# Mean subtraction by centred constants in the first attention's combination of two streams

### Which function is being tuned?

```python
pos_retrieved = _pos_stream(x, base_phases, Wvp, bvp)          # running sums over the tokens
content_retrieved = _content_stream(x, ...)                    # computed before, for all tokens
gates = jax.nn.softmax(jax.nn.relu(x @ Wg1 + bg1) @ Wg2 + bg2, axis=-1)
combined = gates[:, :, 0:1] * pos_retrieved + gates[:, :, 1:2] * content_retrieved
mu = combined.mean(axis=-1, keepdims=True)
var = ((combined - mu) ** 2).mean(axis=-1, keepdims=True)
normed = (combined - mu) / jnp.sqrt(var + 1e-05) * ln_g + ln_b
return x + normed @ Wo + bo
```

### Which lines change?

`centre` is a 128 x 64 constant, two stacked identities minus 1/64 in every entry. It takes the place of the identity in the content product and in the making of `cs_diag`, so both products come out with their mean over D already subtracted, and their gated sum is the centred value itself. The sum, scaling and subtraction of the mean go, and the semaphore of the uncentred sum with them. On VectorE the variance of tile g - 1 moves ahead of the sums of tile g + 1, and the normalising of g - 1 ahead of the residual of g - 3 and of `centre_next`. Some of the unread products go.

```diff
# content0, GpSimd and VectorE
-                        pool.tensor_tensor(cs_diag[:, turned, :], early[:, c["stack2"]].unsqueeze(1).to_broadcast([128, T, D]),
+                        pool.tensor_tensor(cs_diag[:, turned, :], centre[:, :].unsqueeze(1).to_broadcast([128, T, D]),
...
                     dve.wait_ge(c_tanh, 1)
+                    chain.link(dve.tensor_scalar(centre[:, :], early[:, c["stack2"]], -1.0 / D, None, ALU.add))
# combine0
-        UNREAD, UNREAD_END = {0: 2, 1: 2, 2: 2, 3: 1}, {N - 2: 1, N - 1: 2}
+        UNREAD, UNREAD_END = {0: 2, 1: 1}, {N - 2: 1, N - 1: 2}
...
                 def mixing(g):
                     t0, n = TILES[g]
-                    mean = stats[g % 2][:, 0, :]
+                    dve.wait_ge(con_set, g + 1)
                     dve.wait_ge(pos_set, g + 1)
-                    dve.wait_ge(con_set, g + 1)
-                    chain.link(dve.tensor_tensor(mix[:, 0:n, :], pos[g % 2][:, 0:n, :], con[g % 2][:, 0:n, :], ALU.add))
-                    dve.sem_inc(mix_set, 1)
-                    chain.link(dve.tensor_reduce(mean[:, 0:n], mix[:, 0:n, :], axis=AX.X, op=ALU.add))
-                    chain.link(dve.tensor_scalar(mean[:, 0:n], mean[:, 0:n], 1.0 / D, None, ALU.mult))
-                    dve.tensor_tensor(cen[g % 2][:, 0:n, :], mix[:, 0:n, :], over(mean, n), ALU.subtract).then_inc(cen_set, 1)
+                    dve.tensor_tensor(cen[g % 2][:, 0:n, :], pos[g % 2][:, 0:n, :], con[g % 2][:, 0:n, :], ALU.add).then_inc(cen_set, 1)
...
                 def normalise(g):
                     n = TILES[g][1]
+                    dve.wait_ge(cen_set, g + 1)
                     dve.wait_ge(rstd, g + 1)
...
                 for g in range(N + 3):
+                    if 1 <= g <= N:
+                        variance(g - 1)
                     if g + 1 < N:
                         sums(g + 1)
-                    if 1 <= g <= N:
-                        variance(g - 1)
                     if g < N:
                         mixing(g)
+                    if 1 <= g <= N:
+                        normalise(g - 1)
                     if g == N + 2:
                         normalise_next()
                     if 3 <= g:
                         residual(g - 3)
                     if g == N:
                         centre_next()
-                    if 1 <= g <= N:
-                        normalise(g - 1)
...
# ScalarE: contents(g) and positions(g)
-                    need(act, mix_set, g - 1)
+                    need(act, cen_set, g - 1)
...
# TensorE: contents(g)
                             last = pe.matmul(psC[0][rows, k, :], phi[rows, 0, (t0 + k) * HALF_B:(t0 + k + 1) * HALF_B],
-                                             ident[rows, rows], start=True, stop=True)
+                                             centre[rows, :], start=True, stop=True)
```

More of the change, by code:

```diff
@@ L306, in attention0 @@
         gates = sb("gates", [B, 2, L])
+        centre = sb("centre", [128, D])
         cs = sb("cs", [128, L])
@@ L309, in attention0 @@
         project0(nc, early, c, h, n_all, minus_half, nT, phi, gate_diff)
-        content0(nc, early, c, h, n_all, nT, phi, gate_diff, gates, cs, cs_diag)
-        combine0(nc, early, c, h, nT, phi, gates, cs, cs_diag, late_in, first)
+        content0(nc, early, c, h, n_all, nT, phi, gate_diff, gates, cs, cs_diag, centre)
+        combine0(nc, early, c, h, nT, phi, gates, cs, cs_diag, centre, late_in, first)
 def project0(nc, early, c, h, n_all, minus_half, nT, phi, gate_diff):
@@ L502, in reduced_angle, with content0 @@
     chain.link(dve.tensor_scalar(ang, ang, -PI_BELOW, None, ALU.max))
-def content0(nc, early, c, h, n_all, nT, phi, gate_diff, gates, cs, cs_diag):
+def content0(nc, early, c, h, n_all, nT, phi, gate_diff, gates, cs, cs_diag, centre):
     HB = BG // 2
@@ L657, in _, with combine0 @@
                     keep_outputs(i)
-def combine0(nc, early, c, h, nT, phi, gates, cs, cs_diag, late_in, first):
+def combine0(nc, early, c, h, nT, phi, gates, cs, cs_diag, centre, late_in, first):
     W = 8
@@ L669, in combine0 @@
         con, pos = [sb(f"content_t{k}", [B, W, D]) for k in range(2)], [sb(f"position_t{k}", [B, W, D]) for k in range(2)]
-        mix, sq, normed = sb("mix", [B, W, D]), sb("sq", [B, W, D]), [sb(f"normed{k}", [B, W, D]) for k in range(2)]
+        sq, normed = sb("sq", [B, W, D]), [sb(f"normed{k}", [B, W, D]) for k in range(2)]
         cen, stats = [sb(f"cen{k}", [B, W, D]) for k in range(2)], [sb(f"stats{k}", [B, 3, W]) for k in range(2)]
@@ L679, in combine0 @@
         psX = ps("psX", 128, 512)
-        UNREAD, UNREAD_END = {0: 2, 1: 2, 2: 2, 3: 1}, {N - 2: 1, N - 1: 2}
+        UNREAD, UNREAD_END = {0: 2, 1: 1}, {N - 2: 1, N - 1: 2}
         psC, psQ, psW = ([x[:, :].rearrange("b (t d) -> b t d", d=D) for x in y] for y in (psC, psQ, psW))
-        (step, half_set, P_mm, z_set, Q_mm, C_mm, con_set, pos_set, mix_set, cen_set, sq_set, rstd_asked, rstd, normed_set,
+        (step, half_set, P_mm, z_set, Q_mm, C_mm, con_set, pos_set, cen_set, sq_set, rstd_asked, rstd, normed_set,
          N_mm, NT_set, W_mm, added, next_centred, next_squared, next_asked, next_rstd, next_set, next_hi, next_lo) = room.sems(
-            "step half_set P_mm z_set Q_mm C_mm con_set pos_set mix_set cen_set sq_set rstd_asked rstd normed_set "
+            "step half_set P_mm z_set Q_mm C_mm con_set pos_set cen_set sq_set rstd_asked rstd normed_set "
             "N_mm NT_set W_mm added next_centred next_squared next_asked next_rstd next_set next_hi next_lo")
```

### Where does the old version spend its time?

The page is one execution under the profiler, slowest core; times in us unless marked ns, Lnnn a source line. Parts: engine busy times, 40 slices in busy tenths (PEclk is TensorE's granted clock), DMA queues, the critical chain, the costliest instruction groups (busy, mean ns, idle before and its releaser), DMA issues. The chain is left out here.

```text
span 1096.8 us, 23393 instructions
## 1 busy us (share of the span) xinstructions
PE 1006.8 (92%) x8389; PEld 723.9 (66%) x8389; DVE 802.9 (73%) x1969; ACT 579.9 (53%) x1331; POOL 406.5 (37%) x404
## 2 busy tenths in 40 slices
PE   5798989879999999998988789988999999999997
PEld 1376856567677767775765567765777777777774
DVE  2596858957776776677777589966877778777775
ACT  2275746565655556564337666765444444444441
POOL 3132902312433343333357568710133333333333
PEclk9899999999999999999999999999999999999999
DMA  8300000003223322322001000000122221211122
GB/s 221 142 2 1 3 2 1 1 14 86 49 51 76 71 50 50 83 65 50 1 19 50 7 2 2 2 3 0 51 65 69 73 65 55 56 55 56 56 56 67
DMA packets 76423, 50.16 MB, mean 46 GB/s; under 512 B 4196, under 2 KB 75124, under 8 KB 75924
## 3 DMA queue, kind: packets, MB, share of 16 engines
q1 hardware_dynamic: 75972, 44.59, 15.8%
q0 software_dynamic: 336, 4.07, 0.9%
HBM read 45.99 MB, written 2.66 MB: 44 GB/s over the span
## 5 line engine op out<-in xcount | busy, mean ns | idle before, releaser
L1576 PE MATMUL moe_psU<-moe_nT_parts,moe_w_hi 128*128 128x320 f32 x988 | 324.4, 340 | 12.4 <-DVE moe_hid L1480 7.6
L1576 PE MATMUL moe_psU<-moe_nT_parts,moe_w_lo 128*128 128x320 f32 x988 | 296.3, 310 | 0.0
L1576 PEld LDWEIGHTS moe_psU<-moe_nT_parts,moe_w_hi 128*128 128x128 f32 x988 | 187.4, 190 | 68.7 <-issue 41.8
L1222 ACT ACTIVATE moe_hid<-moe_psU,middle 128x320 f32<-128x320 f32 x312 | 149.6, 527 | 99.7 <-PE moe_psU L1576 98.1
L1217 ACT ACTIVATE moe_silu<-moe_psU 128x320 f32<-128x320 f32 x286 | 123.7, 438 | 139.9 <-PE moe_psU L1576 115.4
L1576 PEld LDWEIGHTS moe_psU<-moe_nT_parts,moe_w_lo 128*128 128x128 f32 x988 | 188.1, 190 | 0.7 <-issue 0.7
L1480 DVE TENSOR_TENSOR moe_hid<-moe_psU,moe_silu 128x320 f32<-128x320 f32 x286 | 131.3, 484 | 34.5 <-ACT moe_silu L1217 28.7
L1108 POOL TENSOR_TENSOR moe_y_sum<-moe_y_sum,moe_y 128x320 f32<-128x320 f32 x96 | 81.6, 871 | 145.4 <-DVE moe_y L1441 81.7
L1591 PE MATMUL moe_psY<-moe_hid,late 128*64 128x320 f32 x800 | 118.7, 439 | 0.0
L1591 PE MATMUL moe_psY<-moe_hid,middle 128*64 128x320 f32 x800 | 118.7, 439 | 0.0
L139 POOL TENSOR_TENSOR moe_stats<-moe_stats,minus_half 128x5 f32<-128x5 f32 x26 | 30.4, 1171 | 186.7 <-DVE moe_stats L1323 186.7
(11 more groups left out here) (367 smaller groups left out, 1904.2 us busy)
## 6 DMA issues: line engine op xcount, KB each, us to landing
moe_share<-shares SPq DMA_DIRECT2D x208, 160.0 KB, 4.4
images<-in_x SPq DMA_DIRECT2D x8, 576.0 KB, 11.5
late<-in_late POOLq DMA_DIRECT2D x1, 2263.5 KB, 11.3
out_tokens<-h SPq DMA_DIRECT2D x13, 160.0 KB, 1.8
middle<-in_middle POOLq DMA_DIRECT2D x1, 1554.0 KB, 6.9
project_turns<-in_turns SPq DMA_DIRECT2D x8, 160.0 KB, 2.2
early<-in_early SPq DMA_DIRECT2D x1, 1043.0 KB, 19.8
turns_first<-in_turns SPq DMA_DIRECT2D x4, 160.0 KB, 2.3
```

The source lines that it names most:

```text
L1222: act.activation(hid[hid_of(g, u)][:, :], psU[u % 4][:, 0:HALF], ACT.Relu, bias=late[:, c["b1"]][:, k:k + 1]).then_inc(hid_act, 1)
L1576: last = pe.matmul(psum[:, 0:HALF], w[:, col:col + SPLIT], moving, start=(part == 0), stop=(part == 1))
```

### How long did it take before?

| what | us |
|---|---|
| time, median of 3 runs | 1093.69 (1091.11 to 1099.24) |
| the profiled execution, its own time | 1098.7 |
| its span in the profile | 1096.8 |
| TensorE busy with products, whole span | 1006.8 (92%) |
| VectorE busy, whole span | 802.9 (73%) |
| ScalarE busy, whole span | 579.9 (53%) |
| GpSimd busy, whole span | 406.5 (37%) |
| `combine0`, from its first product to the last VectorE instruction | 148.6 to 223.2 |
| one tile of 8 tokens, 196.20 to 203.65: busy TensorE / VectorE / ScalarE / GpSimd | 6.56 / 6.92 / 4.67 / 2.02 |

### What happened to the run time?

The kernel needs nearly the same time, 0.4% less.

| what | before | after |
|---|---|---|
| time, median of 20 runs each, us | 1095.84 (1091.11 to 1100.78) | 1091.95 (1086.82 to 1101.34) |
| ratio | | 0.996 (0.9942 to 0.9979) |
| the profiled execution, its own time, us | 1098.7 | 1086.82 |
| its span in the profile, us | 1096.8 | 1085.0 |
| VectorE busy, whole span, us | 802.9 | 790.3 |

The kernel is 0.4% faster, by the interval between 0.2% and 0.6%, or 2.3 to 6.4 us. Single executions of this program scatter by more than the gain, and the profile after is of the quickest of its 20 runs, so the two spans (11.8 us apart) do not measure it. The two stretches of the last rows hold the changed stage alone: together they are 3.1 us shorter.

What follows compares the result with a forecast made beforehand. The prediction took VectorE to pace steady tiles at 7.45 us, with the position-value loop bounding them at 6.92 us after the change. It summed 1093.7 - 2 - 0.5 + 0.3 to about 1091.7 and forecast 1091.8 us, range 1086.5 to 1096.5.

Steps and rivals of the forecast that it cites:

- VectorE paced the tiles at 7.45 us and could run at 5.7: Steady tiles: VectorE runs without a wait at 7.45 us; shorter mixing saves 1.77 us a tile, allowing about 5.7 us.
- The loop of sums, position products and position values: Steady tiles: single-buffered position values wait for the previous tile's sums and stand behind its products, limiting tiles to 6.92 us.
- Only about four of the tiles gain: Changed stage: first sums already come at 6.92 us, so about four intervals gain 0.5 us each, some 2 us.
- No more than 0.5 us at the end of the stage: Stage end: two shorter mixings worth 3.5 us, but the exposed GpSimd power and serial variances leave at most 0.5 us.
- The constant costs a few tenths in the content stage: Early in the content stage: the added constant costs a few tenths of a us, entered as 0.3 us.
- The unread products that go stood in idle time of TensorE: TensorE: the removed unread products stood in its idle time; no term for them in the sum.
- The other side: Stage start or into the experts: lower granted clock slows products, eating the gain; 1097 us, no separate chance given.

### Why was the prediction right, and which term was too small?

The main cause of the gain is the shorter mixing on VectorE: with the mean subtracted by the constants alone, and VectorE's passes and the unread products (products on TensorE that nobody reads) as before, the kernel ran at 0.9954 of the time before (0.9924 to 0.9984), as the whole change did (0.996). The new order of the passes alone, with all unread products kept, gave 1.000 (0.9977 to 1.0023), and lengthened the stage in its profile by 2.6 us. The paced part below is the stretch from the running sums of the first tile of 8 tokens to those of the last, with seven intervals of one tile each; the end is the stretch from there to the first product of the experts.

- **VectorE paced the tiles at 7.45 us and could run at 5.7.** Nearly right. Without its wait a tile after the change holds it for 6.92 - 1.08 = 5.84 us. It lost its three passes, and is busy for 5.53 us of a tile, where it was busy for 6.92 us of 7.45.
- **The loop of sums, position products and position values, through the one buffer of the values, stops it at 6.92 us.** Right, and tested: each tile took 6.92 us after the change, with VectorE waiting 1.08 us for the values in the steady tiles, and with the values issued ahead of the products a full tile took 6.3 to 6.4 us and the paced part 42.8 us instead of 48.4. This is where the larger part of the gain on VectorE went: of 7.45 - 5.84 = 1.61 us a tile, 0.53 us became time and 1.08 us became waiting.
- **Only about four of the tiles gain, 0.5 us each, some 2 us.** Right but for the count: the paced part went from 50.13 to 48.44 us, 1.69 us. Of its seven intervals three were at 6.92 us already, the fourth gained 0.08 us and three gained 0.53 or 0.54 each.
- **No more than 0.5 us at the end of the stage, of the 3.5 us that two short mixings are worth there.** This is the term that was too small. The end went from 21.04 to 19.66 us, 1.38 us. The mechanism was the one described: the last normalising waits for GpSimd's power, 1.80 us in the kernel after. What was mis-sized is the price: the prediction set 3 us or more against the 3.5, the profile shows 2.1. Waits of 1.80 us for the power, 0.84 us more for the last position values (1.17 against 0.33) and 0.18 us for a projection stand against a variance pass of 0.80 us that the new order puts ahead of the last sums and so out of this stretch. With the centring and the old order the end took 19.27 us, 1.77 less than before; the new order gave back 0.4 of it.
- **The constant costs a few tenths in the content stage.** Too large: two groups of products that stand around it start 3.76 us apart with it and 3.61 to 3.63 without, 0.13 us.
- **The unread products that go stood in idle time of TensorE.** Right for the profile of the kernel after, whose clock was 1.00 in every tile and in the end; it is that of the quickest of 20 runs. Whether they are without worth in general is open. With the mean still on VectorE and the new order, the kernel without them ran at 1.0052 of the time before (1.0019 to 1.0086), the one with them at 1.000 (0.9977 to 1.0023), and these intervals overlap. In one profile each, the first had two tiles at a clock of 0.80 and a paced part of 53.2 us, the second no tile below 0.91 and 50.5 us. But one of the two slow tiles lies where both kernels have the same products, so part of the difference can be chance.
- **The other side: the clock falls and the kernel takes 1097 us.** It did not happen in the profile after the change, and the median stayed below. But the runs give it some ground: TensorE idled 2.33 us in the end in all four kernels with the new order, and in three of them slower products came soon behind it (the clock of the end was 0.93, 0.86 and 0.84), while it was 1.00 in the three profiles with the old order. One of the three is the changed kernel with the position values first, at 0.84; the changed kernel itself was the fourth and stayed at 1.00. That the gap is the cause is not shown.

The predicted time was 1091.8 us, the measured one 1091.95, and that this is so close is luck. The terms of the sum make a gain of 2.2 us on 1093.7, which is 1091.5 and not the 1091.7 that the prediction wrote. The measured gain of the medians was 3.9 us, and the median of 20 runs before was 1095.84, 2.1 us above the median of three that the sum started from. The two errors cancelled. In the stage's own profiles the gain is 3.1 us, less 0.1 for the constant, within the measured 2.3 to 6.4.

What is above that goes with the granted clock of the runs. A straight line through time and mean clock falls by about 7 us for each 0.01 of clock. At a clock of 0.985 it gives 1092.4 us for the 20 runs after, and 1094.6 and 1095.5 us for 19 and 13 runs of the kernel before on two chips. So at the same clock the change is worth an estimated 2.2 to 3.1 us. The mean clocks were 0.985 after and 0.982 before, and no run tells whether the change has to do with this.

### What carries over to other kernels?

An engine that never waits sets the pace only down to the next loop; look for a stretch of the same trace where that engine has little to do, and its period there is the floor. A single buffer that is refilled behind other products makes such a loop, and the order of two groups that wait for the same event was worth more here (5.7 us in the paced part, of which 2.1 us were lost again in the end) than the three passes that the change removed (1.7 us). It was measured on top of the change: while VectorE still needs 7.45 us a tile, the same exchange could shorten few tiles, which no run tested. At the end of a stage nothing covers a pass that waits, so an order that is free in the steady tiles can cost there.

### What did the runs show of the hardware?

GpSimd's power over 128 x 8 values took 2.01 to 2.03 us when it started while VectorE was in an addition with both operands in SBUF, and 1.64 or 1.65 us otherwise, in all seven profiles. Both in one kernel, the one with the centring in the old order:

```profile
209.47 2.02 POOL L700 TENSOR_TENSOR combine_stats<-combine_stats,combine_halves 128x8 f32<-128x8 f32 x1 [1.66 <-DVE combine_stats L738]
213.15 1.64 POOL L700 TENSOR_TENSOR combine_stats<-combine_stats,combine_halves 128x8 f32<-128x8 f32 x1 [1.66 <-DVE combine_stats L738]
```

At 209.47 VectorE was in this pass; at 213.15 it was in the residual, which has one operand in PSUM:

```profile
209.30 0.69 DVE L731 TENSOR_TENSOR combine_cen<-combine_position_t,combine_content_t 128x512 f32<-128x512 f32 x1
...
212.98 0.68 DVE L751 TENSOR_TENSOR h<-h,combine_psW 128x512 f32<-128x512 f32 x1
```

The wait of VectorE confirms the difference: from the start of the scaling to the normalising that needs the power it is 210.83 - 208.85 = 1.98 us with the quick power, in the kernel of the new order alone, and 200.98 - 198.62 = 2.36 us with the slow one. The Trainium skill, GPSIMD Engine Reference, section 8 (Key points), names this: GpSimd contends with VectorE's instructions that have two SBUF inputs. The trace agrees, with 0.38 us, for an addition that is under way when the power starts. One that starts later did not lengthen it: after the change the power at 199.52 us took 1.64 us, though such an addition started at 200.60.

The granted clock did not follow the gaps of TensorE in a fixed way. In the end of the stage TensorE idled 2.33 us after the change and in the kernel with the new order alone and all unread products. In the first the projection behind the gap took 1.13 us, in the second 2.05 us, first line and second:

```profile
206.58 1.13 PE L894 MATMUL combine_psW<-early,combine_normedT 128*128 128x128 f32 x8 [2.33 <-DVE h L751]
```

```profile
212.27 2.05 PE L897 MATMUL combine_psW<-early,combine_normedT 128*128 128x128 f32 x8 [2.33 <-DVE h L754]
```

The granted clock of the two end stretches was 1.00 and 0.93; of the two levels, 2.4 and 1.2 GHz, the second projection ran mostly at the lower. The Trainium skill, TensorE: Matmul & The Clock Gate, Part 1, What's actually happening, calls the warm-up "run-variable". The two profiles of the unchanged kernel agree: from 50 to 60 us the clock was 0.79 in one and 1.00 in the other. A comparison of one profile with another is therefore only as good as the stretches in which both had the full clock.
